# A state-space scan: chunk states in one block, decay sums and a block-diagonal copy brought by transfers

**Profile.** One profiled execution on the slowest core, in us unless ns is written; L12 is line 12 of the kernel. 1 busy time (PEld: TensorE's weight loads), 2 busy tenths in 40 slices (PEclk: granted clock), 3 DMA queues, 4 the chain that ended last, 5 costly groups with the idle time before them and its releaser, 6 DMA issues. The chain is left out here.

```text
span 1658.8 us, 43050 instructions
## 1 busy us (share of the span) xinstructions
PE 1403.1 (85%) x11690; PEld 1107.7 (67%) x11691; DVE 1088.4 (66%) x4493; ACT 783.0 (47%) x2158; POOL 501.7 (30%) x520
## 2 busy tenths in 40 slices
PE   4758999999999999946767760499999999999797
PEld 3636777777777777733444440488888888888686
DVE  2337888888888888746888872266666666666122
ACT  3536677677677677522323210145454545455011
POOL 6200000000000000013577776444444444444000
PEclk9978999999999999857978875699999999999899
DMA  4213343343343344311332332466566556664685
GB/s 148 85 35 99 125 139 107 116 147 106 108 141 121 108 133 130 105 52 54 101 115 100 109 109 91 150 175 186 180 180 186 176 176 182 180 182 146 230 304 191
DMA packets 126309, 228.32 MB, mean 138 GB/s; under 512 B 38194, under 2 KB 83892, under 8 KB 126132
## 3 DMA queue, kind: packets, MB, share of 16 engines
q1 hardware_dynamic: 69488, 132.92, 25.5%
q0 software_dynamic: 20352, 57.37, 9.4%
q10 hardware_dynamic: 36420, 37.44, 8.4%
HBM read 102.21 MB, written 125.44 MB: 137 GB/s over the span
## 5 line engine op out<-in xcount | busy, mean ns | idle before, releaser
L1564 POOL DMA_INDIRECT y_rows<-p_y,p_to x228 | 218.7, 959 | 263.7 <-ACT p_y L1723 137.0
L1614 PE MATMUL p_y<-p_w,p_hT 88*128 x912 | 234.9, 379 | 0.0
L744 POOL TENSOR_TENSOR small<-small,c_minus_half 128x1 f32<-128x1 f32 x32 | 30.4, 949 | 628.5 <-DVE small L857 628.5
L1358 POOL DMA_INDIRECT x_rows<-row,scatter_to x192 | 188.9, 984 | 99.9 <-issue 56.5
L1697 ACT ACTIVATE p_th<-p_h 128x176 f32<-128x176 f32 x230 | 73.1, 318 | 300.7 <-DVE p_picked L1651 184.6
L1596 PE MATMUL p_h<-p_w,p_xT 128*128 x920 | 191.2, 331 | 12.7 <-issue 4.9
L693 ACT ACTIVATE xbd<-xdt 32x128 f32<-32x128 f32 x512 | 157.1, 307 | 39.6 <-DVE xdt L804 34.1
L1667 DVE SCALAR_TENSOR_TENSOR p_h<-p_th,p_h 128x176 f32<-128x176 f32 x230 | 77.7, 338 | 146.5 <-ACT p_th L1697 145.0
L1596 PEld LDWEIGHTS p_h<-p_w,p_xT 128*128 128x128 f32 x920 | 138.7, 191 | 39.2 <-issue 32.5
L1614 PEld LDWEIGHTS p_y<-p_w,p_hT 88*128 88x128 f32 x912 | 154.9, 190 | 12.4
L758 DVE SCALAR_TENSOR_TENSOR acc<-xw,c_conv_w,acc 128x128 f32<-128x128 f32 x480 | 142.9, 348 | 26.7 <-ACT acc L660 22.2
(11 more groups left out here) (250 smaller groups left out, 2850.3 us busy)
## 6 DMA issues: line engine op xcount, KB each, us to landing
x_rows<-fill SPq DMA_DIRECT2D x128, 479.5 KB, 5.1
p_xe<-x_rows ACTq DMA_DIRECT2D x234, 137.0 KB
p_y<-y_rows SPq DMA_DIRECT2D x32, 768.0 KB, 5.1
p_w<-in_w SPq DMA_DIRECT2D x128, 176.0 KB
p_x<-in_x SPq DMA_DIRECT2D x16, 512.0 KB, 3.8
xin<-in_x SPq DMA_DIRECT2D x32, 128.0 KB, 2.1
out<-p_res ACTq DMA_DIRECT2D x8, 512.0 KB, 3.2
y_rows<-p_y,p_to POOLq DMA_INDIRECT x228
```

The lines of the kernel that those rows point to most:

```text
L1358: nc.gpsimd.indirect_dma_start(tok["x_rows"], bass.IndirectOffsetOnAxis(ap=tok["scatter_to"][:, r, t, k:k + 1], axis=0), tok["row"][:, r, ...
L1564: pool.indirect_dma_start(y_rows, bass.IndirectOffsetOnAxis(ap=to[:, q], axis=0), ys[:, q], None)\
L1614: last = nc.tensor.matmul(ps_y[q % 2][:, 0:H], hT[:, q % 2, k * TILE:(k + 1) * TILE], w2[:, bass.ds(buffer, 1), k * H:(k + 1) * H].rearran ...
```

**Starting point.**

| what | value |
|---|---|
| median of 3 runs | 1661.26 us (1658.83 to 1662.71) |
| the profiled execution, its own time | 1660.69 us |
| the profiled execution, its span | 1658.8 us |
| one tile of the scan, from one chunk-state product of the trace to the same one a tile later (402.48 to 420.47) | 17.99 us |
| TensorE, VectorE, ScalarE busy, share of the span | 85%, 66%, 47% |
| 16 block-diagonal copies on ScalarE, one tile | 5.08 us |

**Reference program.**

```python
A_cum = jnp.cumsum(dA, axis=-1)
Lmat = jnp.exp(_segsum(dA))
Y_diag = jnp.einsum('bclhn,bcshn,bhcls,bcshp->bclhp', Ccn, Bcn, Lmat, Xc)
decay_states = jnp.exp(A_cum[..., -1:] - A_cum)
states = jnp.einsum('bclhn,bhcl,bclhp->bchpn', Bcn, decay_states, Xc)
...
state_decay = jnp.exp(A_cum)
Y_off = jnp.einsum('bclhn,bchpn,bhcl->bclhp', Ccn, prev_states, state_decay)
Y = (Y_diag + Y_off).reshape(b, t, NH, P) + D[None, None, :, None] * Xh
```

**Patch.** The token sums on TensorE and the matrix `spread` are gone. The decays of each channel are now loaded from DRAM into `et` by four transfers a tile, each of which repeats a head's row eight times, and ScalarE takes the exponential in place. The sixteen ScalarE copies to `xbd` are sixteen transfers from SBUF to SBUF; for contiguous runs, VectorE writes `xdt` with the head group innermost, and TensorE reads `xbd` as weights with a stride of 16 elements. The four chunk-state products stand together, after `y_off0`. On SyncE's queue the loads of sums come first in the round and the fills last.

```diff
-            def tile_round(n, q, ahead=True):
+            def load_token_sums(n, q):
+                sp.wait_ge(s["out_done"], done(n, 2))
+                for b in range(XB):
+                    rows = cum_t[b, bass.ds(n, 1)].rearrange("a h t -> (a h) t")
+                    sp.dma_start(et[:, q, b * TILE:(b + 1) * TILE],
+                                 rows[:, None, :].to_broadcast([NH // XB, P, TILE])).then_inc(s[f"et_loaded{q}"], 16)
+            def spread(n, q):
+                sp.wait_ge(s["x_dt"], done(n))
+                sp.wait_ge(s["y_diag"], done(n, 2))
+                for ch in range(CT):
+                    for h in range(HQ):
+                        sp.dma_start(xbd[CH * h:CH * h + CH, q, ch, h, :],
+                                     xdt[CH * ch:CH * ch + CH, q, HG * P * h:HG * P * h + HG * P]).then_inc(s[f"spread{q}"], 16)
+            def tile_round(n, q, ahead=2):
+                if ahead > 1:
+                    sp.wait_ge(s["d3"], done(n))
+                    load_sums(n + 2, q)
                 sp.wait_ge(s["xl"], done(n, 2))
                 sp.dma_start(xin[:, q], ...)
+                if ahead > 0:
+                    load_token_sums(n + 1, 1 - q)
+                    spread(n + 1, 1 - q)
                 for j in range(4):
                     sp.dma_start(blank_rows[...], kept["fill"][...])
-                if ahead:
-                    sp.wait_ge(s["d3"], done(n))
-                    sp.wait_ge(s["e_sum"], done(n))
-                    load_sums(n + 2, q)
...
-                pe.wait_ge(s["e_exp"], done(n, 1))
+                pe.wait_ge(s["x_dec"], done(n, 1))
...
-            def token_sums(n, q):
-                pe.wait_ge(s["x_dec"], done(n))
-                for b in range(XB):
-                    last = nc.tensor.matmul(pd[:, b * 128:(b + 1) * 128], c["spread"][0:NH, b * 128:(b + 1) * 128],
-                                            cum[:, q], start=True, stop=True)
...
-                                                xbd[:, q, ch, g, :], m[:, q, ch, g, :], start=False,
+                                                xbd[:, q, ch].rearrange("p h (c g) -> p (h c) g", g=HG)[:, :, g], m[:, q, ch, g, :], start=False,
...
+            def chunk_states(n, q, ahead):
+                pe.wait_ge(s["x_dec"], done(n))
+                if ahead > 0:
+                    pe.wait_ge(s["e2"], done(n + 1))
+                    pe.wait_ge(s["e3"], done(n + 1))
                 for b in range(2):
-                    ch, rows = 2 * b + j, slice(CH * (2 * b + j), CH * (2 * b + j) + CH)
-                    last = nc.tensor.matmul(ring[j][NS * b:NS * b + NS, :], bn[rows, q, :], xdec[rows, q, :],
-                                            start=True, stop=True)
+                    for j in range(2):
+                        rows = slice(CH * (2 * b + j), CH * (2 * b + j) + CH)
+                        last = nc.tensor.matmul(ring[j][NS * b:NS * b + NS, :], bn[rows, q, :], xdec[rows, q, :],
+                                                start=True, stop=True)
...
-                states(n, q, 0, ahead)
+                carried(n, q, 0)
+                chunk_states(n, q, ahead)
                 if ahead > 0:
                     c_times_b(n + 1, 1 - q)
                 if ahead > 1:
                     project_xbc(n + 2, 0)
-                states(n, q, 1, ahead)
+                carried(n, q, 1)
...
-                nc.scalar.activation(et[:, q], pd[:], ACT.Exp).then_inc(s["e_exp"], 1)
+                nc.scalar.activation(et[:, q], et[:, q], ACT.Exp).then_inc(s["e_exp"], 1)
...
+                        nc.vector.tensor_tensor(out[:, q].rearrange("p (h c g) -> p g h c", h=HQ, c=P),
+                                                px.rearrange("p (g h) c -> p g h c", h=HQ), ...
```

More of the change, by code:

```diff
@@ L86, in _ @@
                 sp.sem_clear(sem)
-SCAN_SIGNALS = ("proj_x0 proj_xbc proj_gate tap0 tap0_older0 tap0_older1 conv0 tap1 tap1_older0 tap1_older1 conv taps_halo conv_tanh xbc gate_tanh gate turned_x turned_bc moved_bc b_kept "
+SCAN_SIGNALS = ("proj_x0 proj_xbc proj_gate tap0 tap0_older0 tap0_older1 conv0 tap1 tap1_older0 tap1_older1 conv taps_halo conv_tanh xbc gate_tanh gate turned_x turned_bc moved_bc b_kept spread0 spread1 "
                 "cb_done cb_masked cum_loaded0 cum_loaded1 "
-                "d0 d1 d2 d3 e0 e1 e2 e3 m0 m1 m2 m3 x_dt x_dec spread y_diag e_sum e_exp y_off0 y_off1 "
+                "d0 d1 d2 d3 e0 e1 e2 e3 m0 m1 m2 m3 x_dt x_dec y_diag et_loaded0 et_loaded1 e_exp y_off0 y_off1 "
                 "s0 s1 decayed0 state0 decayed1 state1 "
@@ L104, in prepare @@
     early = ("ident", "minus_half", "ln_w", "w_dt", "dt_bias", "a_log", "later", "whole0", "whole1")
-    late = ("w_xbc", "w_gate", "conv_b", "conv_w", "until32q", "until", "spread", "ones", "w_out", "norm_w", "skip")
+    late = ("w_xbc", "w_gate", "conv_b", "conv_w", "until32q", "until", "ones", "w_out", "norm_w", "skip")
     later = [name for name in src if name not in early + late]
@@ L402, in scan @@
 def scan(nc, s, c, res, kept, x_tiles, x_rows, cum_rows):
-    cum_t = cum_rows.rearrange("h (n t) -> n h t", t=TILE)
+    cum_t = cum_rows.rearrange("(b h) (n t) -> b n h t", b=XB, t=TILE)
     cum_l = cum_rows.rearrange("(g h) (n c l) -> n c h g l", h=HQ, c=CT, l=CH)
@@ L432, in scan @@
         by_end, by_begin = kept["by_end"], kept["by_begin"]
-        cum = sb("cum", [NH, 2, TILE])
         et = sb("et", [128, 2, CI])
@@ L464, in load_sums @@
             def load_sums(n, q):
-                sp.dma_start(cum[:, q], cum_t[bass.ds(n, 1)].rearrange("a h t -> (a h) t")).then_inc(s[f"cum_loaded{q}"], 16)
                 for ch in range(CT):
@@ L479, in tile_round @@
                                  kept["fill"][0:112].rearrange("p a b -> p (a b)")).then_inc(s["filled"], 16)
-                if ahead:
-                    sp.wait_ge(s["d3"], done(n))
-                    sp.wait_ge(s["e_sum"], done(n))
-                    load_sums(n + 2, q)
             load_sums(0, 0)
             load_sums(1, 1)
+            load_token_sums(0, 0)
+            spread(0, 0)
             with sp.Fori(0, NT // 2 - 1) as it:
@@ L489, in _ @@
                     tile_round(2 * it + q, q)
-            tile_round(NT - 2, 0, ahead=False)
-            tile_round(NT - 1, 1, ahead=False)
+            tile_round(NT - 2, 0, ahead=1)
+            tile_round(NT - 1, 1, ahead=0)
             sp.wait_ge(s["filled"], 16 * 4 * NT + LEAD)
@@ L537, in decay_sums @@
             def decay_sums(n, q, chunks, use):
-                pe.wait_ge(s[f"cum_loaded{q}"], 16 * (2 * CT + 1) * use + 16 * (2 * CT + 1) + LEAD)
+                pe.wait_ge(s[f"cum_loaded{q}"], 16 * 2 * CT * use + 16 * 2 * CT + LEAD)
                 for ch in chunks:
@@ L548, in decay_sums, with within_chunks @@
                                      start=True, stop=True).then_inc(s[f"d{ch}"], 1)
-            def token_sums(n, q):
-                pe.wait_ge(s["x_dec"], done(n))
-                for b in range(XB):
-                    last = nc.tensor.matmul(pd[:, b * 128:(b + 1) * 128], c["spread"][0:NH, b * 128:(b + 1) * 128],
-                                            cum[:, q], start=True, stop=True)
-                last.then_inc(s["e_sum"], 1)
-            def within_chunks(n, q, chunks):
+            def within_chunks(n, q, chunks, use):
                 xbc = cv[:, q].rearrange("p a b c -> p a (b c)")
-                pe.wait_ge(s["spread"], done(n))
+                pe.wait_ge(s[f"spread{q}"], 16 * CT * HQ * use + 16 * CT * HQ + LEAD)
                 pe.wait_ge(s["y_both"], done(n, 1))
@@ L576, in within_chunks, with carried @@
                     last.then_inc(s["y_diag"], 1)
-            def states(n, q, j, ahead):
-                if ahead > 0:
-                    pe.wait_ge(s[f"e{2 + j}"], done(n + 1))
+            def carried(n, q, j):
                 if j == 0:
@@ L590, in states @@
                 last.then_inc(s[f"y_off{j}"], 1)
-                for b in range(2):
-                    ch, rows = 2 * b + j, slice(CH * (2 * b + j), CH * (2 * b + j) + CH)
-                    last = nc.tensor.matmul(ring[j][NS * b:NS * b + NS, :], bn[rows, q, :], xdec[rows, q, :],
-                                            start=True, stop=True)
-                last.then_inc(s[f"s{j}"], 1)
+            def chunk_states(n, q, ahead):
[3 more added lines that the diff above has]
+                    pe.wait_ge(s["e3"], done(n + 1))
+                for b in range(2):
+                    for j in range(2):
+                        rows = slice(CH * (2 * b + j), CH * (2 * b + j) + CH)
+                        last = nc.tensor.matmul(ring[j][NS * b:NS * b + NS, :], bn[rows, q, :], xdec[rows, q, :],
+                                                start=True, stop=True)
+                        if b == 1:
+                            last.then_inc(s[f"s{j}"], 1)
             def project_out(n, q):
@@ L616, in tile_round @@
                     project_out(n - 1, 1 - q)
```

(49 more changed lines are left out.)

**Outcome.** The edit cost 9.9% of the run time.

The changed kernel takes 1824.58 us (median of 4 runs, 1822.39 to 1827.69), the kernel before beside it 1660.05 us: a ratio of 1.0992, 95% interval 1.0976 to 1.1007. It is 164.5 us slower, 5.3 us for each of 31 rounds of the scan. The span of the profiled execution is 1820.5 us.

What follows compares the result with a forecast made beforehand. The prediction took SyncE's queue issue as the bound, about 18.4 us a tile where one took 17.99; 0.4 x 31 = 12 us added to the kernel before gave 1673 us, range 1612 to 1712.

Steps and rivals of the forecast that it cites:

- The queue's issue becomes the bound, and TensorE's freed time goes into waiting for the copies: In the scan, SyncE's queue sets about 18.4 us a tile; TensorE waits for the block-diagonal copies; 12 us added in all.
- The sum of the queue's round: SyncE's queue, per tile: loads of sums, input row, fills, copies and decays total 17.9 us, or 19 if a copy takes 0.5.
- The term for the copies: SyncE's queue, per tile: sixteen block-diagonal copies at 0.43 us each, gap included.
- The other side: Copies issue in 0.3 us or less, queue needs 15.5 us, VectorE and TensorE set 16.5: about 1615 us; faster had 0.39.
- TensorE loses 2.1 us a tile, which would bring some 45 us: TensorE in the scan: token sums (1.04 us) and one chunk-state block (1.07) go; alone some 1.5 us a tile, 45 in all.
- Strided weights would take back part of the 2.1 us: TensorE's diagonal products: weights read with a stride of 16 elements may load slower; a lesser risk, no separate size or chance.
- A lower clock hides in the slack: TensorE in its waits for the block-diagonal copies: a lower granted clock adds no time; no size given.

**Why the prediction was right in its direction and wrong in its size.**

The main cause of the slowdown is the time that SyncE's queue needs to issue sixteen more transfers a tile, 10.30 us of a 23.53 us round. With the copies given back to ScalarE and all else kept, the kernel took 1670.3 us in place of 1824.6, and with the same bytes moved by four wide transfers, which leave the block diagonal unformed, 1662.4 us. Sixteen transfers that nobody uses, added to the kernel before, cost 98 us. The forecast was 1673 us, between 1612 and 1712, and slower with a chance of 0.53.

- *The queue's issue becomes the bound, and TensorE's freed time goes into waiting for the copies* was right. From 200 to 700 us the queue waits for nothing, while every compute engine got slack: TensorE fell from 99.21 to 78.69 us busy in 100, and in the tile read from the trace it waits 4.31 us for the copies.
- *The sum of the queue's round* is the step that failed: 17.9 us by the smallest issue seen, 18.4 as the estimate, 23.53 measured. The term for the copies was mis-sized, and with it the tile that the queue allows: 0.43 us for one with its gap, taken from the quickest small load (four partitions), where the copies' 10.30 us are 0.64 each, 16 x 0.21 = 3.4 us a tile more. The four loads of decays took 2.95 us, 0.74 each with the gap, where the input row's 0.57 had been used (0.7 more). Loads of sums that stand right behind the fills took 5.59 us in place of 4.76, and the fills up to the next load 4.05 in place of 3.41. Together 5.6 us in the round read. What makes the issues behind the fills longer stays open. The prediction had taken the lowest row as the price and allowed 0.5 for a copy as the high end (19 us), although a load of sums in the same rows took 0.58 without its gap.
- *The other side*, copies that issue in 0.3 us or less and a tile of 16.5 us, about 1615 us in all, did not come: 0.63 us is twice that. (At 0.3 us the prediction's own prices give a round of 15.8 us, not 15.5.) Nor would a cheap queue have brought 1615 us with this layout: without the queue's bound the kernel took 1662.4 and 1670.3 us, no less than before. The Trainium skill (DMA: Bandwidth & Descriptors, section "Issuing engines are not separate DMA queues") says that the time to initiate a transfer is usually small relative to the transfer. Here it is about a third, 0.64 us of the queue against 1.8 us from issue to landing (median), and a queue of 33 issues a tile adds these up. The Trainium skill (Perfetto Trace Analysis, section "What 'DMA-bound' means") names the issuing sequencer as a bound of its own, shown by a track that is solid with DMA slices; the trace agrees, with no wait of the queue from 200 to 700 us.
- *TensorE loses 2.1 us a tile, which would bring some 45 us* was nearly right for its work: the token sums are gone and all four state products take 1.09 us, together 1.9 us from start to start. But not all of it is time won. With the decays and the block of states alone the kernel took 1629.5 us, 31.7 less than before, and a tile 17.19 us, 0.80 less. Waits of 1.1 us came in. The largest, 0.77 us, is for VectorE's second state step, because the pair of products that had filled it was moved ahead.
- *Strided weights would take back part of the 2.1 us* was right and larger than "a lesser risk": with ScalarE's copies the new layout alone costs 40.8 us. Each group of diagonal products takes 1.24 us in place of 0.76, twice a tile, together 0.96 us, and VectorE's write of the scaled input 1.02 in place of 0.68. A tile is 1.18 us longer, 18.37 against 17.19. Under the queue's bound this stays hidden. The Trainium skill (SBUF — State Buffer, section "Door 1: The DMA port swizzle") says that SBUF has lines of 16 bytes and that each access to a new line pays a penalty; the longer times with strides of 64 bytes, on the read of the weights and on VectorE's write, agree with it in direction.
- *A lower clock hides in the slack* was right as far as seen: the granted clock was 0.84 over the sampled 100 us, and 0.50 right behind TensorE's wait, with products at 2.08 us where they had taken 1.16, but the period is that of the queue's own issues, which no engine holds up.

Undone in this order, the parts are 154.3 us lost by the copies' issues, 40.8 us lost by the layout, and 31.7 us won by the rest: 163.4 us, against 164.5 measured beside the first runs of the kernel before. Another order would divide it otherwise, since the queue's bound hides the other two.

**What to carry to other kernels.**

Before moving work from an engine to transfers, add up the round of the issuing queue as for any engine, with each transfer at the cost that transfers of the same kind show, not the cheapest; where the trace has none of that kind, let the range reach beyond its dearest small issue. In this kernel the count of transfers made the time, not their bytes: four wide ones held the queue a quarter as long as sixteen narrow ones. When freed time doesn't become time won, see what the moved instruction had been filling.

**What the runs showed of the hardware.**

- A transfer from SBUF to SBUF held SyncE's queue for about 0.63 us, whether 32 partitions (10.09 us for 16) or 128 (2.47 us for 4), and whether or not anyone used it (10.06 us for 16 idle ones).
- Issues right behind the fills were longer: with the idle transfers the same kind of load took 1.18 us there and 0.34 later in the round. The DMA engines were 0.98 busy behind the fills of the changed kernel (423.94 to 425.95); that this is the reason is not shown.
- Behind 4.31 us of waiting TensorE's granted clock was 0.50, and eight products took 2.08 us; at 1.00 they took 1.16.
- Four chunk-state products on four different groups of 32 rows took 1.09 us together, two of them 1.07.
- A stride of 64 bytes made 64 weight loads with their products of 32 columns go from 0.76 to 1.24 us, and a VectorE multiplication of 128 x 512 from 0.68 to 1.02 us when its output had that stride.
